# ScalarE copies each slab product one group later, behind the next group's small one-hots

### What is the reference?

```python
h = relu(layernorm(x))
# L0: two max convolutions (segment_max over the edges of each node)
msg = x[src] @ W_msg + edge_attr @ W_edge
agg = where(isneginf(segment_max(msg, dst)), 0, segment_max(msg, dst))
c = leaky_relu(agg + x @ W_root + b)          # twice, then x = x + c
h = relu(layernorm(x))
# L1: two mean convolutions (segment_sum over the same edges, divided by the degree)
h = x @ W_self + (segment_sum(x[src], dst) / max(deg, 1)) @ W_neigh + b   # relu between; x = x + h
```

### Which lines change?

`copy_slab` of group g is issued on ScalarE after `lo_offs`, the staging of the gather's indices, and `lo_hots` of group g + 1, and in routed turns ahead of that group's two `copy_gone`. The last group of four turns is copied in its own group, so that the store follows it as before. No instruction is added or dropped, and the order of the other engines stays.

```diff
+            def copy_last_window(i, c, g, quarter, flush=True):
+
+                if g > 0:
+                    copy_slab(i, c, g - 1, quarter)
+                elif quarter > 0:
+                    copy_slab(i - 1, c, GPI - 1, quarter - 1)
+                if flush and (quarter, g) == (3, GPI - 1):
+                    copy_slab(i, c, g, quarter)
+
             def edge_turn(i, c, quarter=None):
                 for g in range(GPI):
                     if quarter is not None:
@@
                     stage_indices(i, c, g)
                     if quarter is not None:
                         lo_hots(i - 1, c, g)
-                        copy_slab(i, c, g, quarter)
+                        copy_last_window(i, c, g, quarter)
@@ edge_turn_routed
                     lo_hots(i - 1, c, g)
                     if g > 0:
+                        copy_last_window(i, c, g, quarter, False)
                         copy_gone(i + 1, c, 2 * g - 2)
                         copy_gone(i + 1, c, 2 * g - 1)
-                    copy_slab(i, c, g, quarter)
+                        if (quarter, g) == (3, GPI - 1):
+                            copy_slab(i, c, g, quarter)
+                    else:
+                        copy_last_window(i, c, g, quarter)
```

### What did one profiled run look like?

How to read it: one execution, slowest core, us unless ns; L and a number is a source line. 1 busy time by engine, 2 the same in 40 slices (tenths; PEclk the granted TensorE clock), 3 DMA queues, 4 the chain that set the end, 5 groups by cost and what they waited for, 6 DMA issues and landing times.

```text
span 4518.8 us, 116545 instructions
## 1 busy us (share of the span) xinstructions
PE 3770.2 (83%) x32992; PEld 2767.5 (61%) x32992; DVE 3127.6 (69%) x10974; ACT 2390.3 (53%) x6898; POOL 2643.6 (59%) x2692
## 2 busy tenths in 40 slices
PE   5544578898898898867889889889889885999999
PEld 5212256666666666655666666666666664777777
DVE  4877678888888888837888888888888885311111
ACT  3443466666666666635666666666666665100000
POOL 5675566776677676756667677767767665100000
PEclk9567689999999999968999999999999996899999
DMA  4333344444444444434444444444444443666676
GB/s 129 93 97 102 89 118 141 150 139 133 148 141 139 143 149 132 142 94 122 148 148 129 144 145 135 143 149 130 143 148 137 136 149 96 223 237 240 253 277 221
DMA packets 222414, 670.06 MB, mean 148 GB/s; under 512 B 77571, under 2 KB 83986, under 8 KB 202866
## 3 DMA queue, kind: packets, MB, share of 16 engines
q1 hardware_dynamic: 123462, 451.80, 29.5%
q0 software_dynamic: 84992, 132.32, 13.5%
q10 hardware_dynamic: 13612, 82.69, 4.4%
HBM read 419.69 MB, written 246.90 MB: 148 GB/s over the span
## 4 chain that ended last, share of the span: by engine, by line
PE 51%; DMA 15%; issue 11%; DVE 9%; POOL 7%; ACT 5%; DVEq 1%; ACTq 1%; SPq 0%; POOLq 0%
PE psum L1163 13%; PE psum L1094 13%; PE psum L1215 10%; DMA slabs<-new_slab 10%; PE psum L1153 7%; PE psum L1174 6%; POOL rows L611 5%; DMA rows<-table,idx 4%; ACT lo_off L885 2%; POOL agg L681 2%; DVE scanned L1484 2%; DVE win_key L1468 2%; PE psum L1070 2%; DVE rank_hot L1645 1%; ACT win_lo L892 1%
## 5 line engine op out<-in xcount | busy, mean ns | idle before, releaser
L611 POOL DMA_INDIRECT rows<-table,idx x2512 | 2476.1, 986 | 1133.7 <-issue 738.9
L1215 PE MATMUL psum<-win_key,win_lo 128*128 128x392 bf16 x3200 | 728.9, 354 | 474.1 <-ACT win_lo L892 263.3
L1468 DVE TENSOR_SCALAR win_key<-iota_k,keyT 128x392 bf16<-128x392 f16 x3200 | 1061.6, 332 | 25.9 <-PE psum L1215 21.7
L885 ACT ACTIVATE lo_off<-iota_k,loT 128x128 f16<-128x128 f16 x3200 | 1021.2, 392 | 45.6 <-issue 45.0
L1484 DVE SCALAR_TENSOR_TENSOR scanned<-scanned,maskf,psum 128x96 f32<-128x96 f32 x3232 | 986.3, 305 | 5.2
L906 ACT CAST new_slab<-psum 128x392 bf16<-128x392 f32 x800 | 388.2, 485 | 1009.0 <-PE psum L1215 690.6
L1215 PEld LDWEIGHTS psum<-win_key,win_lo 128*128 128x128 bf16 x3200 | 287.8, 102 | 774.0 <-ACT win_lo L892 316.4
L1475 DVE TENSOR_TENSOR psum<-rows,psum 128x384 f32<-128x384 f32 x628 | 350.3, 558 | 536.0 <-PE psum L1153 247.3
L1153 PE MATMUL psum<-w_edge,attr 128*128 128x384 f32 x1620 | 670.7, 517 | 11.7 <-DMA attr<-in_attr_s_dram 10.7
L1163 PE MATMUL psum<-tparts,xs 128*128 128x288 bf16 x4410 | 649.7, 306 | 0.0
L1163 PE MATMUL psum<-tparts,hot_odd 128*128 128x288 bf16 x4508 | 600.0, 287 | 12.5 <-issue 12.5
(11 more groups left out here) (182 smaller groups left out, 1983.6 us busy)
## 6 DMA issues: line engine op xcount, KB each, us to landing
slab<-slabs SPq DMA_DIRECT2D x100, 1568.0 KB, 6.6
scanned_rows<-scanned SPq DMA_DIRECT2D x202, 768.0 KB
slabs<-new_slab ACTq DMA_DIRECT2D x50, 1568.0 KB
route<-routes SPq DMA_DIRECT2D x186, 320.0 KB
attr<-in_attr_s_dram SPq DMA_DIRECT2D x204, 256.0 KB
rows<-table,idx POOLq DMA_INDIRECT x2512, 2.5
table<-msg SPq DMA_DIRECT2D x20, 240.0 KB
out_dram<-xs ACTq DMA_DIRECT2D x9, 240.0 KB
```

The source lines that it names most:

```text
L611: pool.indirect_dma_start(rows[:, g, k, :], None, table, bass.IndirectOffsetOnAxis(ap=idx[:, g, k:k + 1], axis=0)).then_inc(landed(c, g)[0 ...
L885: last = nc.scalar.activation(lo_off[:, r, :], iota_k[:, 0:P], ACT.Abs, bias=loT[:, ds(at + r, 1)], scale=-1.0)
L1215: last = nc.tensor.matmul(ps_win[w % 2][:, 0:KEYS], win_lo[:, w % 2, r, :], win_key[:, w % 2, r, :], start=r == 0, stop=r == WCH - 1)
L1468: return nc.vector.tensor_scalar(win_key[:, w % 2, r, :], iota_k[:, 1:], keyT[:, ds(at, 1)], None, ALU.is_equal)
```

### What were the times without the change?

| what | value |
|---|---|
| time, median of 3 runs | 4524.32 us (4523.6 to 4534.13) |
| the profiled execution's own time | 4520.58 us |
| its span in the trace | 4518.8 us |
| mean granted TensorE clock | 0.902 of full speed |
| busy: PE, DVE, POOL, ACT | 83%, 69%, 59%, 53% |
| chain that ended last: PE, DMA, issue | 51%, 15%, 11% |
| of it, DMA slabs<-new_slab | 10% |
| `copy_slab` L906, x800 | mean 485 ns |
| `copy_gone` L921, x1092 | mean 390 ns |
| `lo_offs` L885, four for each group, x3200 | mean 392 ns (they overlap; four take 1.28 us) |
| `lo_hots` L892, x800 | mean 630 ns |
| store slabs<-new_slab L965 | x50, 1568 KB each |

### What was expected?

TensorE was taken to hardly stop except behind 43 slab stores. Winning 2.2 us of hole and 1.3 us of slow stretch at each gives about 150 us, so 4375 us, range 4310 to 4440 us.

### Did it help?

The kernel now needs 4.8% less time.

The changed kernel takes 4306.93 us (median of 4 runs, 4297.7 to 4317.99) against 4523.96 us (median of 4, 4514.64 to 4534.13): ratio 0.9521, 95% interval 0.9488 to 0.9554. It is 217 us faster.

The account below looks back on a forecast made before the run.

Parts of the forecast that it names:

- The copy that waits for the store holds group 1's one-hots back: Behind each slab store, the first slab copy holds ScalarE 7.51 us with `lo_hots` behind it; TensorE idles 5.62 us.
- The hole shrinks from 5.62 us to 1.1 us (for VectorE's large one-hots) and 2.3 us (for `copy_gone`): TensorE's idle time behind each store was to split into two shorter waits, 2.2 us less in all.
- 3.5 us for each store, 150 us: Saving behind each store, 2.2 us of hole plus 1.3 us of slow stretch, times 43 stores.
- the slow stretch: TensorE's window and collects behind the hole run 0.65 and 1.7 us slower; 1.3 of 2.3 us was to be won.
- Elsewhere I expect little; index staging still waits for VectorE, which leaves 0.15 us of 0.45: In ordinary routed turns, the third group's window waits 0.45 us for win_lo; perhaps 0.15 us could be won.
- `copy_gone` comes later and TensorE has no slack for it: Each `copy_gone` 0.48 us later over some 180 routed turns: 87 us, 4610 us without store gains; slower given 0.03.

### Why the gain was larger than predicted

The main cause of the measured 217 us: in ScalarE's order the slab copy stood ahead of the next group's one-hots. Behind each store that copy waited for the store, about 7.3 us (315.7 us in 43 times), and TensorE idled without one-hots; moving this one copy alone made the kernel 141 us faster (ratio 0.9687, 0.966 to 0.9714). In all other groups the copy waited for TensorE's own product; moving all but the first made it 99 us faster (0.9788, 0.9765 to 0.9812). By turns, the turn behind a store is 3.4 us shorter (22.27 to 18.89), the second and third of four turns 0.65 and 0.55 us (14.95 to 14.30, 15.00 to 14.45), the fourth is not, and the 20 turns before the routed ones gave 29.1 us. The prediction had the first part and valued the rest at almost nothing.

- **"The copy that waits for the store holds group 1's one-hots back": right.** With only these one-hots put ahead of the copy the kernel was 105 us faster (ratio 0.9773). With only the gather indices ahead of it, it was unchanged (1.0004).
- **"The hole shrinks from 5.62 us to 1.1 us (for VectorE's large one-hots) and 2.3 us (for `copy_gone`)": right in kind.** Averaged over the 42 turns behind a store, TensorE now waits 0.8 us at group 1's window, all of it for win_key, and 1.6 us for `copy_gone`; these are the two waits that were named. It waits 1.0 us more for win_key at the other windows of that turn, which was not foreseen. That the sum is 3.4 us, as predicted, is partly luck.
- **"3.5 us for each store, 150 us": about right.** The turn behind a store fell by 3.4 us in the changed kernel, 43 times that are 145 us. Of it 2.7 us come with this copy alone (22.27 to 19.54, 117 us in all), and 0.5 us with the others alone (22.27 to 21.74). The expectation that the slow stretch should mostly vanish held: the granted clock fell behind 42 of 42 stores before and behind 15 of 42 in the changed kernel. With only the first copy moved it still fell behind 25; there 16 collects behind 3.34 us of idling took 3.04 us, not 2.12. The slow stretch by itself is worth less than was put down for it: filling TensorE's hole with useless matmuls took it away behind every store and won 36 us, where 2.3 us times 43 are 99.
- **"Elsewhere I expect little; index staging still waits for VectorE, which leaves 0.15 us of 0.45": this step failed, and with it the range.** The second and third of four turns fell by 0.65 and 0.55 us, about 50 us over 44 groups of turns. There index staging hardly waits for VectorE: never in the 42 second turns of the changed kernel, and 6 times in the third. In one second turn of the changed kernel, VectorE's add that releases group 1's indices starts at 1482.74 and takes 0.55 us, ScalarE stages them at 1483.41, right behind its `lo_offs`, and group 0's window starts only at 1484.47. The prediction carried the late add of the turn behind a store over to every turn. In the fourth turn its reason holds: staging waits for VectorE in 37 of 41 cases, 1.4 us a turn, and nothing was won (15.17 to 15.29 us). The prediction also took TensorE's idle row of 0.45 us for the whole price, where the distance between the two windows shrank by 0.62 us (3.24 to 2.62).
- **The 20 turns before the routed ones were left out of the sum: the second step that failed.** They gave 29.1 us. There TensorE has no collects and follows ScalarE from group to group, as the rows at the end of this section show.
- **"`copy_gone` comes later and TensorE has no slack for it", the way to slower: it does cost, but only behind a store.** In the changed kernel TensorE waits 68.7 us for those copies in the whole run, 66.9 of them in the turns behind stores, where they stand behind the waiting copy; in ordinary turns they cost nothing visible.

The gain probably did not grow further because GpSimd's gathers set the pace now. One gather takes 985 ns, and 13.5 us of issue lie between the 48 of four turns, 60.8 us together; TensorE's own work is less, about 57.2 us (four times the 14.30 us of a turn without waits). GpSimd stood waiting for 6.0 us in four turns before and for 2.1 us in the changed kernel. The changed kernel's stores are 62.4 and 63.4 us apart, and with a store of a quarter of the size they were still 61.75 and 62.17 us apart. This also fits the fourth turn, which did not get shorter (15.17 to 15.29 us): VectorE waits there for rows, 1.9 us on average. That the gathers are the bound is read from these times; no run made them faster.

### How the turns that are not routed got faster

Timeline of the kernel before in turn 2: start, length, what, idle before. Within the turn each window starts 3.9 us behind the last, and each slab copy waits for it, with the next one-hots behind:

```profile
168.59 1.47 PE L1215 MATMUL psum<-win_key,win_lo 128*128 128x392 bf16 x4 [1.18 <-issue]
...
170.09 0.48 ACT L906 CAST new_slab<-psum 128x392 bf16<-128x392 f32 x1 [1.60 <-PE psum L1215]
170.47 1.27 ACT L885 ACTIVATE lo_off<-iota_k,loT 128x128 f16<-128x128 f16 x4
...
171.78 0.63 ACT L892 ACTIVATE win_lo<-lo_off 128x512 bf16<-128x512 f16 x1
...
172.50 1.47 PE L1215 MATMUL psum<-win_key,win_lo 128*128 128x392 bf16 x4 [1.18 <-issue]
```

The loop is window 1.47, copy 0.48, `lo_offs` 1.28 and `lo_hots` 0.63 us, with what lies between them. The same place in the changed kernel:

```profile
167.11 0.84 PE L1228 MATMUL psum<-win_key,win_lo 128*128 128x392 bf16 x4 [0.66 <-DVE win_key L1481]
...
168.41 0.47 ACT L906 CAST new_slab<-psum 128x392 bf16<-128x392 f32 x1
...
169.62 0.84 PE L1228 MATMUL psum<-win_key,win_lo 128*128 128x392 bf16 x4 [1.02 <-DVE win_key L1481]
```

The windows are 2.5 us apart and wait for VectorE. Those shown run at the higher clock; over a stretch of 16 us here (160 to 176 us) the granted clock is 0.50 before and 0.71 in the changed kernel, so a part of the gain may be the clock's. Over the 20 turns this gives only 29.1 us, as the 16 gathers of such a turn (about 20.3 us by the numbers above) and the extra work between turns stay. This stretch also varies from one profile to the next where its code is as before: the fifth store came between 607.7 and 620.5 us in the four kernels that leave these turns alone, and between 576.4 and 580.0 us in the three that move their copies, so some us of the 29.1 are uncertain.

### What carries over to other kernels?

In an in-order engine, ask of each instruction that may wait long (here for a DMA, or for another engine's product) what stands behind it that the rest needs sooner, and put that ahead; deferring the copy by one group needed no new buffer, since two PSUM banks were there. By the Trainium skill, "Perfetto Trace Analysis", Tensor Engine Instruction, ScalarE, VectorE and GpSimd are strict FIFOs; the trace of the kernel before agrees, as behind a store `lo_offs`, which needed nothing new, started only behind the copy and its wait of 7.51 us:

```profile
1493.36 0.48 ACT L906 CAST new_slab<-psum 128x392 bf16<-128x392 f32 x1 [7.51 <-DMA slabs<-new_slab]
1493.74 1.28 ACT L885 ACTIVATE lo_off<-iota_k,loT 128x128 f16<-128x128 f16 x4
```

When costing such a move, do the ordinary case by its own rows and multiply it: with the copy behind each store left where it was, the other moves gave 99 us, from about 0.6 us in two of four turns and, in the turns without routes, some tenths of a us in a group. And look at which engine is next: TensorE's holes were worth less as they closed, probably because gathers at about 61 us for four turns stood right behind a 67.4 us period.

### What did the runs show of the hardware?

TensorE's granted clock fell within a wait of 5.6 us and stayed low behind it. Stretches of the kernel before: us, PE busy (instructions), granted clock, DMA share, GB/s:

```profile
1483.47:1490.10 6.63, 6.63 (x95) 1.00 0.98 305
1490.10:1495.73 5.63, 0.01 (x1) 0.82 0.34 116
1495.73:1500.80 5.07, 5.07 (x21) 0.53 0.15 31
1500.80:1550.90 50.10, 48.24 (x466) 1.00 0.45 130
```

The same stretch of work behind one store of the changed kernel:

```profile
1463.81:1482.00 18.19, 15.54 (x160) 1.00 0.62 210
```

Here the holes of 0.3 to 1.1 us left the clock at its upper level (2.4 GHz); the one of 5.6 us brought it to 0.53 of it, which is nearly the lower level (1.2 GHz) throughout. It was so behind 42 of 42 stores in the kernel before. In the changed kernel, where the holes are shorter but not alike, the clock still fell behind 15 of 42; with the hole filled, behind none. With only the first copy moved, the clock was 1.00 in the 4.2 us that held a wait of 3.34 us, and 0.62 in the 4.4 us of work behind it.
The windows show both levels: four matmuls of 392 columns start 0.66 us before the next work at the upper level, 0.17 us each, and in the low stretches they start 0.33 us apart, and the four take 1.47 to 1.51 us. The Trainium skill, "TensorE: Matmul & The Clock Gate", Wait — 56ns, not 53.3ns?, has the distance of two matmuls as their columns by 1.2 GHz, or by 2.4 GHz and about 2.5 ns more; for 392 columns that is, as an estimate from it, 0.33 and 0.17 us, and the trace agrees with both.
Unexpected was how little the clock was worth here: taking the slow stretch away by filling the hole won 36 us in all. The likely reason is that GpSimd's wait for indices stayed (4.7 us in four turns, 4.4 before); no run separates this.
